# Layer 1 by 64x32 tiles in pairs, its first planes in two row parts, and the last layer's mixing off GpSimd

**Profile.** The page is one execution under the profiler, slowest core; times in us unless marked ns, Lnnn a source line. Parts: engine busy times, 40 slices in busy tenths (PEclk is TensorE's granted clock), DMA queues, the critical chain, the costliest instruction groups (busy, mean ns, idle before and its releaser), DMA issues.

```text
span 2597.1 us, 173972 instructions
## 1 busy us (share of the span) xinstructions
PE 2467.7 (95%) x76852; PEld 1591.1 (61%) x76852; DVE 1844.8 (71%) x3360; ACT 1607.5 (62%) x2900; POOL 281.3 (11%) x198
## 2 busy tenths in 40 slices
PE   4999999999999999999999999999999799998959
PEld 2555566666666666666666666666666476764524
DVE  6767787777777776777777766767876565357874
ACT  3666677777777777777777777777777431121300
POOL 0100021110000000000000000001210033131030
PEclk9999999999999999999999999999999899998979
DMA  6789889987888888778888889877777420001304
GB/s 204 247 262 278 269 273 301 307 251 218 259 263 258 270 249 245 220 232 256 265 269 259 263 230 253 240 220 201 208 218 216 136 83 2 2 2 60 86 25 170
DMA packets 168598, 536.93 MB, mean 207 GB/s; under 512 B 40832, under 2 KB 41660, under 8 KB 167104
## 3 DMA queue, kind: packets, MB, share of 16 engines
q1 hardware_dynamic: 168288, 535.73, 69.2%
q0 software_dynamic: 224, 0.06, 0.0%
HBM read 467.84 MB, written 67.78 MB: 206 GB/s over the span
## 4 chain that ended last, share of the span: by engine, by line
PE 87%; DVE 6%; DMA 2%; issue 2%; SPq 1%; ACT 1%; DVEq 0%; ACTq 0%
PE pc L1429 25%; PE pc L1414 19%; PE pc L1521 10%; PE py L1458 9%; PE pn L1445 8%; PE pw L1445 5%; PE pc L1593 3%; PE pc L1628 2%; PE pw L1416 2%; PE pn L1416 2%; DMA patch<-planes_d 1%; DMA X<-xt 1%; SPq L465 1%; DVE mhl L1011 1%; DVE mhl L1013 1%
## 5 line engine op out<-in xcount | busy, mean ns | idle before, releaser
L1429 PE MATMUL pc<-patch,fwx 64*32 64x512 f16 x24576 | 854.4, 381 | 22.0 <-DMA patch<-planes_d 12.2
L1005 DVE TENSOR_TENSOR sqr<-sqr,sqi 128x512 f32<-128x512 f32 x768 | 486.1, 688 | 445.0 <-ACT sqi L785 428.4
L1414 PE MATMUL pc<-patch,fwx 64*32 64x512 f16 x12288 | 726.6, 378 | 5.3 <-DMA patch<-planes_x 5.2
L1013 DVE TENSOR_TENSOR mhl<-mag,mhl 128x512 f16<-128x512 f32 x768 | 621.7, 809 | 26.3
L1429 PEld LDWEIGHTS pc<-patch,fwx 64*32 64x32 f16 x24576 | 448.8, 92 | 262.0 <-issue 38.9
L1414 PEld LDWEIGHTS pc<-patch,fwx 64*32 64x32 f16 x12288 | 401.4, 92 | 247.6 <-issue 53.9
L793 ACT ACTIVATE mag<-sqr 128x512 f32<-128x512 f32 x768 | 458.3, 631 | 19.6 <-DVE sqr L1005 19.5
L1445 PE MATMUL pn<-patch,fwx 64*32 64x512 f16 x6144 | 436.8, 382 | 0.5 <-issue 0.5
L1445 PE MATMUL pw<-patch,fwx 64*32 64x512 f16 x6144 | 436.5, 382 | 0.7 <-issue 0.7
L1416 PE MATMUL pn<-patch,fwx 64*32 64x512 f16 x6144 | 389.2, 380 | 0.5 <-issue 0.5
L1416 PE MATMUL pw<-patch,fwx 64*32 64x512 f16 x6144 | 386.5, 377 | 0.0
(11 more groups left out here) (195 smaller groups left out, 2340.8 us busy)
## 6 DMA issues: line engine op xcount, KB each, us to landing
patch<-planes_x SPq DMA_DIRECT2D x1024, 136.2 KB, 4.3
patch<-planes_d SPq DMA_DIRECT2D x1024, 136.2 KB, 2.9
patch<-planes_d SPq DMA_DIRECT2D x256, 545.0 KB, 5.6
planes_d<-HL SPq DMA_DIRECT2D x12, 714.0 KB, 7.2
HL<-basis SPq DMA_DIRECT2D x32, 256.0 KB, 2.6
out<-X SPq DMA_DIRECT2D x32, 256.0 KB, 2.1
X<-xt SPq DMA_DIRECT2D x24, 256.0 KB, 6.9
wload<-ibasis SPq DMA_DIRECT2D x6, 1024.0 KB, 8.1
```

Of the source, the lines that this page charges most:

```text
L1005: nc.vector.tensor_tensor(sqr[:, p, :], sqr[:, p, :], sqi[:, p, :], ALU.add).then_inc(power_done, 1)
L1013: ins = nc.vector.tensor_tensor(mhl[:, par, 1, ORDER[i], :], mag[:, ORDER[i], :], mhl[:, par, 0, ORDER[i], :], ALU.subtract)
L1414: nc.tensor.matmul(quadrant(re_bank[ri], half, img), fwx[rows, buf, wt, 4 + 2 * kt + ri, :], moving, start=first, stop=kt == wt == 1)
L1429: last = nc.tensor.matmul(quadrant(bank, half, img), fwx[64 * t:64 * t + 64, buf, wt, 2 * kt + ri, :], window(buf, img, t, half, h, 4 * kt ...
```

**Old kernel.**

| | us |
|---|---|
| median of 3 runs | 2600.36 (2599.46 to 2601.8) |
| profiled execution, its own time | 2598.89 |
| its span | 2597.1 |
| TensorE busy | 2467.7 (95%) |
| VectorE busy | 1844.8 (71%) |
| ACT busy | 1607.5 (62%) |
| GpSimd busy | 281.3 (11%) |
| TensorE's longest wait after layer 0, for `LLhl` of the last layer | 22.4 |
| its wait for the first planes of layer 1 | 13.47 |
| VectorE busy in 2180 to 2220 us (layer 1) | 19.14 of 40 |

**Computes.**

```
x = x + L0(gn(x))   # 24 complex 15x15 filters per channel, magnitude, transposed, 1x1 mix (768 -> 32), instance norm
x = x + L1(gn(x))   # 5x5 convolution 32 -> 32, reflected borders (through FFT in the reference)
x = x + L2(gn(x))   # per image: mean -> relu(w1) -> w2 gives 3x3 depthwise filters, zero borders
x = x + L3(gn(x))   # Hartley transform, lowest 16x16 modes mixed 32 -> 32 by weights1, transformed back
gn(v) = (v - mean) / sqrt(var + 1e-5)        # 16 groups of 2 channels
L3: X = dht(v)[:16, :16]; Xn = X at negated frequencies (within the 16x16), the same for w
    res = 0.5 * (X w - Xn wn + X wn + Xn w)  # products summed over input channels
```

**Change tried.** Three things. Layer 1's matmuls become 64x32: the input phases of either row parity are a row half of their own, with a bank of their own, and the slots whose taps are all zero are left out (`row_slots`: 5 of 6 row slots over a pair of output row parities). Two tiles are worked on as a pair, the second with its columns swapped, so that the eight positions carry 45 matmuls each; the six banks of `pc` and `py` take three tiles. The eviction of a tile adds two banks, in two instructions for an even tile and four of 64 partitions for an odd one. The planes of job 0 are made in two row parts, of 18 and 46 rows; the first pair of tiles waits for the first part alone. The hidden layer and the filters of layer 2 come later in a job, those of image 3 in job 5. In the last layer VectorE forms the weight sums (between and behind the transform's steps) and all products; GpSimd keeps only the maximum over partitions, and the scale goes onto the modes instead of the weights.

```diff
@@ -191,8 +192,7 @@
         xhl = sb("xhl", [P, 2, 2, B * P], F16, s4)
         xT = sb("xT", [P, 2, 2 * B * P], F16, s4)
         s4.close()
-        prod = sb("prod", [P, B, C, 2 * C], F32, s3)
-        prod0 = sb("prod0", [P, C, 2 * C], F32, s3)
+        prod = sb("prod", [P, 2, C, 2 * C], F32, s3)
         s3.close()
 
         def by_kind(v):
...
@@ -243,6 +243,11 @@
             else:
                 buf, at = HL1, kind * AREA1 * ROW
             return buf[:, at:at + (r1 - r0) * ROW].rearrange("p (r h w) -> p r h w", h=2, w=PADW)[:, :, h, 3:3 + n]
+
+        def row_bank(n, r):
+
+            at = (2 * n + r) % 6
+            return pc[:, at, :] if at < 4 else py[:, at - 4, :]
 
         def cc(name):
             at, n = CONST_AT[name]
...
@@ -353,6 +356,8 @@
         def job(k):
             return (INJOB - 1, INJOB + 1, INJOB + 2, INJOB + 4, INJOB + 3, INJOB + 5, INJOB + 6, INJOB + 7)[k]
 
+        FILTER_IMAGE = [None, 0, 1, 2, None, 3, None, None]
+
         def column(k):
             return 0 if JOBS[k][0] == 1 else (JOBS[k][1] + 1) % B
...
@@ -379,19 +384,21 @@
 
         TILES_BEFORE = [TILES * k for k in range(2 * B + 1)]
 
-        def reflect(engine, rows, link):
-
-
-
-            link(engine.tensor_copy(rows[:, :, 0, 1:1 + WR], rows[:, :, 1, 1:1 + WR]))
-            link(engine.tensor_copy(rows[0:64, :, HR + 1, 1:1 + WR], rows[0:64, :, HR, 1:1 + WR]))
-            link(engine.tensor_copy(rows[64:128, :, HR + 1, 1:1 + WR], rows[64:128, :, HR - 1, 1:1 + WR]))
-            link(engine.tensor_copy(rows[:, :, HR + 2, 1:1 + WR], rows[:, :, 2, 1:1 + WR]))
-            link(engine.tensor_copy(rows[:, :, :, 0], rows[:, :, :, 1]))
+        def reflect(engine, rows, link, top=True, bottom=True):
+
+
+            edge = slice(0 if top else FIRST_ROWS, PR1 if bottom else FIRST_ROWS)
+            if top:
+                link(engine.tensor_copy(rows[:, :, 0, 1:1 + WR], rows[:, :, 1, 1:1 + WR]))
+            if bottom:
+                link(engine.tensor_copy(rows[0:64, :, HR + 1, 1:1 + WR], rows[0:64, :, HR, 1:1 + WR]))
+                link(engine.tensor_copy(rows[64:128, :, HR + 1, 1:1 + WR], rows[64:128, :, HR - 1, 1:1 + WR]))
+                link(engine.tensor_copy(rows[:, :, HR + 2, 1:1 + WR], rows[:, :, 2, 1:1 + WR]))
+            link(engine.tensor_copy(rows[:, :, edge, 0], rows[:, :, edge, 1]))
             for g in range(4):
                 q = rows[32 * g:32 * g + 32]
-                link(engine.tensor_copy(q[:, :, :, WR + 1], q[:, :, :, WR - g % 2]))
-            return engine.tensor_copy(rows[:, :, :, WR + 2], rows[:, :, :, 2])
+                link(engine.tensor_copy(q[:, :, edge, WR + 1], q[:, :, edge, WR - g % 2]))
+            return engine.tensor_copy(rows[:, :, edge, WR + 2], rows[:, :, edge, 2])
 
         block = es.enter_context(nc.Block())
...
@@ -725,26 +732,8 @@
             for k in range(2 * B):
                 low_part(k)
 
-            gp.wait_ge(w3_in, 64)
-            for kt in range(2):
-                a = WL[:, kt, 0, :].rearrange("p (o i) -> p o i", i=C)
-                n = WL[:, kt, 1, :].rearrange("p (o i) -> p o i", i=C)
-                link(nc.gpsimd.tensor_tensor(WW[:, kt, :, 0, :], a, n, ALU.add))
-                link(nc.gpsimd.tensor_tensor(WW[:, kt, :, 1, :], a, n, ALU.subtract))
-
             gp.wait_ge(w3max_ready, 1)
             nc.gpsimd.partition_all_reduce(w3all[:, :], w3max[:, :], P, ABSMAX).then_inc(w3all_ready, 1)
-            gp.wait_ge(w3rec_ready, 1)
-            flat = WW[:, :, :, :, :].rearrange("p k o t i -> p (k o t i)")
-            nc.gpsimd.tensor_scalar(flat, flat, w3rec[:, 0:1], 0.5, ALU.mult, ALU.mult).then_inc(ww_ready, 1)
-            gp.wait_ge(ww_ready, 1)
-
-            gp.wait_ge(XX_ready, 1)
-            for b in range(B):
-                nc.gpsimd.tensor_tensor(
-                    prod[:, b, :, :], WW[:, 1, :, :, :].rearrange("p o t i -> p o (t i)"),
-                    XX[:, 1, b, :, :].rearrange("p t i -> p (t i)").unsqueeze(1).broadcast_to([P, C, 2 * C]),
-                    ALU.mult).then_inc(prod_ready, 1)
 
 
         @block.scalar
...
@@ -842,8 +831,11 @@
                     act.wait_ge(lo_done, k)
                 xb = X[:, b * NPIX:(b + 1) * NPIX]
                 r, sh = rstd[:, column(k):column(k) + 1], shift[:, column(k):column(k) + 1]
-                nc.scalar.activation(PH[:, k % 2, 0, 1:1 + HR, 1:1 + WR], xb.rearrange("p (r w) -> p r w", w=WR),
-                                     ACT.Identity, bias=sh, scale=r).then_inc(hi_done, 1)
+                parts = ((0, FIRST_ROWS - 1, hi_first), (FIRST_ROWS - 1, HR, hi_done)) if k == 0 else ((0, HR, hi_done), )
+                for r0, r1, signal in parts:
+                    nc.scalar.activation(PH[:, k % 2, 0, 1 + r0:1 + r1, 1:1 + WR],
+                                         xb[:, r0 * WR:r1 * WR].rearrange("p (r w) -> p r w", w=WR),
+                                         ACT.Identity, bias=sh, scale=r).then_inc(signal, 1)
                 if k:
                     nc.scalar.activation(t32[:, :], xb, ACT.Identity, bias=sh, scale=r).then_inc(hi_done, 1)
...
@@ -1116,13 +1108,25 @@
 
             ve.wait_ge(y_out, NG + 1)
             ve.wait_ge(norm_ready, job(0) + 1)
-            nc.vector.tensor_scalar(t32[:, :], X[:, 0:NPIX], rstd[:, 0:1], shift[:, 0:1],
-                                    ALU.mult, ALU.add).then_inc(hi_done, 1)
-            ve.wait_ge(hi_done, 2)
-            nc.vector.tensor_tensor(PH[:, 0, 1, 1:1 + HR, 1:1 + WR], t32[:, :].rearrange("p (r w) -> p r w", w=WR),
-                                    PH[:, 0, 0, 1:1 + HR, 1:1 + WR], ALU.subtract).then_inc(lo_done, 1)
-            ve.wait_ge(lo_done, 1)
-            reflect(nc.vector, PH[:, 0, :, :, :], link).then_inc(bordered, 1)
+            for r0, r1 in ((0, FIRST_ROWS - 1), (FIRST_ROWS - 1, HR)):
+                part = slice(r0 * WR, r1 * WR)
+                ins = nc.vector.tensor_scalar(t32[:, part], X[:, part], rstd[:, 0:1], shift[:, 0:1], ALU.mult, ALU.add)
+                if r0 == 0:
+                    link(ins)
+                    ve.wait_ge(hi_first, 1)
+                else:
+                    ins.then_inc(hi_done, 1)
+                    ve.wait_ge(hi_done, 2)
+                ins = nc.vector.tensor_tensor(PH[:, 0, 1, 1 + r0:1 + r1, 1:1 + WR],
+                                              t32[:, part].rearrange("p (r w) -> p r w", w=WR),
+                                              PH[:, 0, 0, 1 + r0:1 + r1, 1:1 + WR], ALU.subtract)
+                if r0 == 0:
+                    link(ins)
+                    reflect(nc.vector, PH[:, 0, :, :, :], link, bottom=False).then_inc(first_rows, 1)
+                else:
+                    ins.then_inc(lo_done, 1)
+                    ve.wait_ge(lo_done, 1)
+                    reflect(nc.vector, PH[:, 0, :, :, :], link, top=False).then_inc(bordered, 1)
 
             group_stats(NG - 1)
             ve.wait_ge(group_stat, 2 * NG)
...
@@ -1204,7 +1208,17 @@
                 for i in range(i0, i1):
                     ve.wait_ge(tile_done, TILES_BEFORE[k] + i + 1)
                     xb = X[:, b * NPIX + i * CHUNK:b * NPIX + (i + 1) * CHUNK]
-                    nc.vector.scalar_tensor_tensor(xb, pc[:, i % 4, :], scale, xb, ALU.mult, ALU.add).then_inc(tile_out, 1)
+                    todo = [(pc[:, i % 4, :], slice(0, P), slice(0, P))]
+                    if layer == 1:
+                        swap = 64 * (i % 2)
+                        todo = [(row_bank(TILES_BEFORE[k] + i, r), slice(p, p + P - swap), slice(p ^ swap, (p ^ swap) + P - swap))
+                                for r in range(2) for p in ((0, 64) if swap else (0, ))]
+                    for n, (acc, ps, to) in enumerate(todo):
+                        ins = nc.vector.scalar_tensor_tensor(xb[to, :], acc[ps, :], scale[to, :], xb[to, :],
+                                                             ALU.mult, ALU.add)
+                        if n == len(todo) // 2 - 1:
+                            link(ins)
+                    ins.then_inc(tile_out, 1)
                     if i > 0:
                         tile_stats(k, i - 1)
...
@@ -1246,12 +1260,11 @@
                 if k <= B:
                     pooled(k - 1)
                 evict(k, 4, 5)
-                if k <= B:
-                    hidden(k - 1)
-                evict(k, 5, 6)
-                if k <= B:
-                    filters(k - 1)
-                evict(k, 6, TILES)
+                if FILTER_IMAGE[k] is not None:
+                    hidden(FILTER_IMAGE[k])
+                evict(k, 5, TILES)
+                if FILTER_IMAGE[k] is not None:
+                    filters(FILTER_IMAGE[k])
                 last = tile_stats(k, NCH - 1)
                 if JOBS[k][0] == 2:
                     link(last)
...
@@ -1261,7 +1274,7 @@
             moments_of(mv3, B)
             finish_norm(LASTJOB, B)
             nc.vector.tensor_copy(ident16[:, :], cc("ident")).then_inc(ident_ready, 1)
```

(109 more changed lines are left out.)

**Predicted.** TensorE was taken to set the pace in layer 1; 25 us from there to the start of layer 2 plus 3 in the last layer make 28 us off 2600.4, so 2572 us, 8 times in 10 between 2563 and 2585.

**Effect.** The edit saved 1.1% of the run time.

The changed kernel takes 2570.23 us (median of 4 runs, 2569.5 to 2574.79) against 2600.45 us before, a ratio of 0.9894 with a 95% interval of 0.9876 to 0.9912. The profiled execution took 2569.61 us, with a span of 2567.7 us, against 2598.89 and 2597.1 us.

The account below looks back on a forecast made before the run.

Parts of the forecast that it names:

- Small tiles lose nothing per round: Layer 1 on TensorE: 64x32 matmuls keep their pace per round, so a tile pair takes about 10.2 us, not 12.0.
- What layer 1 gives of it: Layer 1: 16 pairs give up to 27 us; with the earlier start and late moments, about 25 us in all.
- Image 0 keeps the earlier start and nothing of its tiles: Layer 1: first rows ready 8 us earlier, but image 1's planes chain gains about 7, so image 0 keeps 7 of 15.
- 51 us each down to 42, 47 and 42: Layer 1, images 1 to 3: forecast time per image with the small tiles and late moments in image 2.
- The stall that it charged in image 2: Layer 1, image 2: moments come late with filters behind VectorE's longer evictions, charged with 4 to 5 us.
- The mis-sized term in layer 2: Around the start of layer 2: late moments with filters behind the evictions, charged with 4 to 5 us.
- The last layer: With GpSimd's product gone, first LL comes 10 us earlier, 4 us left by the last; 3 us net after a weight sum.
- lose 1 us for a weight sum: Last layer's transform stage: a weight sum moved to VectorE takes back 1 us of the gain.

**Why the prediction was right, and where its terms were not.**

**The outcome.** The prediction was 2572 us, and 2570.23 us was measured (before: 2600.45). The main cause of the gain is not one thing. Behind layer 0, where the profiled executions show 26.8 us, three parts share it about evenly: the last layer's part alone saved 9.5 us (549.5 to 540.0 us from the end of layer 0), the first planes in two parts saved 8.0 us more (532.0), the 64x32 tiles 9.3 us more (522.7). The other 2.6 us of the span's difference lie in layer 0, whose code is the same and whose length moved by up to 7 us between profiled executions; that is scatter, or an effect of the program around it, which no run here told apart. Scatter alone would do: eight executions of the kernel before, in the series of the experiments, took 2596.56 to 2608.06 us.

**Small tiles lose nothing per round: right.** The prediction took a round of eight 64x32 matmuls, 0.224 us, from layer 0 of the kernel before and got 10.2 us for a pair of tiles instead of 12.0. It is 10.09 us (45 rounds of 0.224), against 11.97 us. Times 16 pairs that is 30 us of matmuls removed, where the prediction wrote 27 (its own 12.0 and 10.2 give 29). The Trainium skill, "TensorEngine Tiling (Array Packing)", gives the array eight tiles in the 64x32 mode; the trace agrees, with eight matmuls of it in 0.224 us.

**What layer 1 gives of it: the direction was right, the size too large.** The prediction charged VectorE's extra evictions with stalls and gave layer 1 with its start, less the loss at the start of layer 2, 25 us. It was 17.3 us: 8.0 for the first planes and 9.3 for the tiles. With the old tiles put back alone, layer 1 took 207.7 us and layer 2 92.0; with the new ones 190.6 and 99.3. So of 30 us of matmuls 17 arrived in layer 1, and 7 of these were given back in layer 2. Where they went:

- Image 0 keeps the earlier start and nothing of its tiles, as foreseen. It takes 52.5 us from its first matmul to image 1's, exactly as before (2050.88 to 2103.35, 2061.03 to 2113.54), because TensorE waits for image 1's planes, 6.2 us (1.0 us with the old tiles).
- For images 1 to 3 the prediction took 51 us each down to 42, 47 and 42. They took 45.6, 48.9 and 43.6 us, 7 us more in all. About 5 us of this is a slip in its own sum, not in its mechanism: four pairs at 1.8 us save 7.2 us per image, which leads from 51 us to 44 and, with the 4 to 5 us charged in image 2, to 48; 42 and 47 have no such source. The stall that it charged in image 2 came at its size: there TensorE waited 3.3 us for moments and 2.0 us for pooled means. In images 1 and 3 it waited 0.8 us for pooled means and 0.7 us for evictions, waits that the prediction had not counted.
- With one instead of two banks evicted per tile (which leaves half of layer 1's sum out), layer 1 took 184.6 us and the waits for evictions and pooled means were gone. The second bank's evictions thus cost up to 6 us in layer 1: 3.0 us in image 0, since image 1's planes then came that much earlier, and 3.0 us in the other images. The latter is not theirs alone, since a cast on VectorE that had lost 7 us to GpSimd in image 3 lost none then. They don't explain the 5.1 us that TensorE still waited for image 1's planes. That GpSimd is on the path to these planes shows where its subtraction was cut into eight: it took 10.22 instead of 8.37 us there, and image 0 grew from 52.5 to 54.1 us. ACT's and the statistics' share was not tested.

**The mis-sized term in layer 2: holds by GpSimd.** The prediction foresaw late moments at the start of layer 2 and charged 4 to 5 us; it was 7.0 us of waiting and 7.3 us of the stage. It put them down to the order of VectorE's work. But the chain that leads to the late moments goes through an instruction that stands still: the cast of the filters, 0.43 us elsewhere, took 7.69 us, once in image 3 and once early in layer 2, because VectorE now comes to the filters just as GpSimd's subtraction of 7.56 us has begun. With that subtraction cut into eight instructions, the work unchanged, the cast took 1.20 us, layer 2 went from 99.3 to 93.1 us, and the kernel took 2563.41 us (515.0 instead of 522.7 us behind layer 0). The filters' new place behind the evictions is not enough for a hold: with half the evictions left out and the filters in the same place, all four casts took 0.43 us, and layer 2 92.4 us. The Trainium skill, "SBUF — State Buffer", section "Who interferes with whom", says that VectorE and GpSimd share a pair of ports, that a cast in a two-port mode or a VectorE instruction with two SBUF inputs can't run beside a GpSimd instruction that reads SBUF, and that the later one waits for the whole instruction. By that rule the trace agrees, though it doesn't name the mode of a cast: the cast and the 128x1 product `var` (7.16 us, 0.16 alone; both inputs from SBUF) stood still, while evictions, which have one input from PSUM, went on at 0.75 us (four in 3.06 us from 2091.61 us on, inside a subtraction). The holds could have been seen beforehand: in the kernel before, `var` had already taken 3.9 us twice and 3.1 us once, the first time up to the end of GpSimd's subtraction at 2143.4 us.

**The last layer: the mechanism was right, half of it was missed.** The prediction read the first product (6.33 us) and the LL products (9.21 us) as slowed by GpSimd's product, and expected VectorE alone to bring the first LL 10 us earlier, 4 us by the last. The new product pair takes 4.51 us, the LL products 0.91 us, and counted from the end of the transform the first LL comes 10.1 us earlier and the last one 5.6 us. The tiles behind it, which the prediction did not count, took 2.3 us longer (1.6 us with this part alone). But it let the transform itself lose 1 us for a weight sum, and that stage gained 5.3 us (115.8 to 110.5 us from the end of layer 2 to the end of the transform), since GpSimd's own weight sums had held VectorE's casts there, 2.45 us for 0.43. The prediction looked for GpSimd's interference only where the chain showed its long products. Alone, the part was worth 9.5 us, not 3.

**What the time owes to chance.** 8 us too much for layer 1 and the start of layer 2, 6.5 us too little for the last layer and 2.6 us of layer 0 nearly cancel. The range held, but that the middle came within 2 us of the measured time is luck: the sum behind it was less good than its result.

**What to carry to other kernels.**

When work is taken off one engine's path, list what paces the stage next before counting the gain, and check each item's gain against the work removed from it: here 30 us of matmuls became 17 in their own stage, because evictions, moments and the next image's planes came due sooner. Before moving VectorE work to another place in the order, look in the trace at what GpSimd runs there; a VectorE instruction far longer than its fellows of the same form is being held, and one long GpSimd instruction may be worth cutting into pieces, except where a chain waits for GpSimd itself: image 0 became 1.6 us longer by it. And look at every stretch in which the removed GpSimd work used to run, not only the one the chain names.

**What was not expected of the hardware.**

A VectorE instruction of 0.16 us on one element per partition took 7.16 us beside a GpSimd subtraction, and a cast of 0.43 us took 7.7 us. Cutting the subtraction in eight made it dearer on GpSimd itself (9.28 us undisturbed and 9.80 us beside VectorE's cast, against 7.44 and 7.56 in one piece) and still brought layer 2 down by 6.2 us. And layer 0, with unchanged code, took from 2042.7 to 2049.7 us in the profiled executions, so a difference of a few us between two variants is better read from the stages behind it than from the whole time.
